# Unread products in three waits of TensorE, and an earlier copy of the first sums, between a retention layer and a routed feed-forward layer

### Which function is being tuned?

```python
x = x + retention(layernorm(x))           # qkv, rotation, decayed causal scores,
                                          # group norm, silu gate, projection
z      = (x - mean) * rsqrt(var + EPS) * ln_g + ln_b
z_sent = mean(z, axis=1)                  # over all 4096 rows of the sequence
z_bn   = (z_sent - bn_mean) * rsqrt(bn_var + EPS) * bn_g + bn_b
probs  = softmax(z_bn @ Wr + br); idx = argmax(probs); gate = probs[idx]
h = relu(z @ W_down[idx] + b_down[idx])   # 1024 -> 64
y = h @ W_up[idx] + b_up[idx]             # 64 -> 1024
x = x + y * gate
```

### Which lines change?

A helper issues n matmuls of the identity with a slice of a weight tile (128x128 by 128x512, bf16) into PO[0], which nobody reads before it is written again. It is called at five places of TensorE's list: 4 after the first sums, 2 after every second of `ty(5)`, `ty(7)`, `ty(9)`, 4 after `ty(10)`, 4 ahead of the second y product, 5 ahead of the first. On VectorE, the copy of the first sums moves ahead of the wait for the last tile's root, and one normalisation (`norm2(13)`) moves behind both.

```diff
+            def keep_busy(n):
+                for _ in range(n):
+                    E.matmul(PO[0][:], ident[:], wp_sb[:, 15, 0:512], start=True, stop=True)
...
             E.matmul(PS[:, 8:9], ones, nsum, start=True, stop=True).then_inc(S["zs0_mm"], 1)
+            keep_busy(4)
             E.wait_ge(S["zs0"], 1)
...
             for t in range(4, N_PRE):
                 ty(t)
+                if t % 2 == 1:
+                    keep_busy(2)
+            keep_busy(4)
             E.wait_ge(S["wd_in"], 16)
...
                     if m < 2:
+                        if m == 1:
+                            keep_busy(4)
                         E.wait_ge(S["bum"], m + 1)
...
                     h_mm(g + 1)
+                if g == 0:
+                    keep_busy(5)
                 for t in tiles:
...
             E.tensor_scalar(a2t[:], mv2[:, 1:2], 1.0 + EPS, EPS * EPS, ALU.mult, ALU.add
                             ).then_inc(S["a2t"], 1)
-            norm2(13)
+            E.wait_ge(S["zs0_mm"], 1)
+            E.tensor_copy(sm[:, 16:25], PS[:, 0:9]).then_inc(S["zs0"], 1)
             E.wait_ge(S["a2r"], NT)
             E.tensor_scalar(na_t[:, NT - 1:NT], mv2[:, 0:1], a_t[:, NT - 1:NT], -1.0, ALU.mult, ALU.mult
                             ).then_inc(S["a2"], 1)
-            E.wait_ge(S["zs0_mm"], 1)
-            E.tensor_copy(sm[:, 16:25], PS[:, 0:9]).then_inc(S["zs0"], 1)
+            norm2(13)
             norm2(16)
```

### Where does the old version spend its time?

How to read it: one execution, slowest core, us unless ns; L and a number is a source line. 1 busy time by engine, 2 the same in 40 slices (tenths; PEclk the granted TensorE clock), 3 DMA queues, 4 the chain that set the end, 5 groups by cost and what they waited for, 6 DMA issues and landing times.

```text
span 1112.9 us, 20008 instructions; the slowest of 8 cores (1108.6 to 1112.9 us)
## 1 busy us (share of the span) xinstructions
PE 1061.9 (95%) x5934; PEld 547.3 (49%) x5934; DVE 738.0 (66%) x1834; ACT 403.8 (36%) x736; POOL 178.7 (16%) x267
## 2 busy tenths in 40 slices
PE   3879998999999999999999999999999999999795
PEld 1335554444455545544444554555444455455673
DVE  3345666676776666676767766666777777667676
ACT  2344433333333333333233333333333333337673
POOL 5011101111111111011111111111111111111240
PEclk9999999999999999999999999999999999999788
DMA  9999433454543433344444334343444443339478
GB/s 180 188 184 164 86 102 79 105 105 105 105 88 93 95 73 90 92 99 105 105 105 99 88 92 88 80 96 86 105 105 105 105 98 85 75 88 324 158 293 313
DMA packets 171815, 134.35 MB, mean 121 GB/s; under 512 B 146110, under 2 KB 146238, under 8 KB 169664
## 3 DMA queue, kind: packets, MB, share of 16 engines
q1 hardware_dynamic: 167904, 112.49, 40.2%
q0 software_dynamic: 3376, 20.46, 10.5%
q10 hardware_dynamic: 432, 0.14, 0.1%
HBM read 82.98 MB, written 31.46 MB: 103 GB/s over the span
## 4 chain that ended last, share of the span: by engine, by line
PE 87%; DMA 7%; DVE 2%; issue 1%; POOL 1%; DVEq 0%; ACT 0%; POOLq 0%; ACTq 0%
PE PA L528 55%; PE PA L548 18%; DMA w_sb<-wqkvg 6%; PE PO L624 2%; PE PO L610 2%; PE PO L613 2%; PE PS L597 1%; PE PT L584 1%; PE PA L801 1%; PE PA L821 1%; PE PT L558 1%; PE PO L821 1%; PE PS L801 1%; DMA x<-x 0%; POOL grs L415 0%
## 5 line engine op out<-in xcount | busy, mean ns | idle before, releaser
L528 PE MATMUL PA<-w_sb,zT 128*128 128x512 bf16 x2976 | 695.4, 380 | 3.2 <-DVE x L946 1.9
L528 PEld LDWEIGHTS PA<-w_sb,zT 128*128 128x128 bf16 x2976 | 288.4, 98 | 295.3 <-issue 6.8
L548 PE MATMUL PA<-wp_sb,aog 128*128 128x512 bf16 x992 | 219.3, 379 | 0.0
L1282 ACT ACTIVATE v_sb<-PA,dneg 128x256 bf16<-128x256 f32 x124 | 58.9, 475 | 331.2 <-PE PA L528 331.2
L988 DVE TENSOR_TENSOR sT<-PS,mask 128x512 bf16<-128x512 f32 x64 | 44.2, 691 | 172.8 <-PE PS L597 172.8
L548 PEld LDWEIGHTS PA<-wp_sb,aog 128*128 128x128 bf16 x992 | 97.0, 98 | 110.6
L1289 ACT ACTIVATE gate<-PA 128x512 bf16<-128x512 f32 x124 | 74.1, 597 | 141.3 <-PE PA L528 141.3
L916 DVE BATCH_NORM_STATS2 gst<-aog 128x6 f32<-128x256 bf16 x120 | 51.1, 426 | 80.5 <-ACT aog L1300 80.5
L981 DVE SCALAR_TENSOR_TENSOR U<-U,dc,PO 128x256 bf16<-128x256 bf16 x240 | 99.3, 475 | 2.0 <-PE PO L624 1.7
L1300 ACT ACTIVATE aog<-PO 128x512 bf16<-128x512 f32 x120 | 70.8, 592 | 0.8 <-PE PO L613 0.8
L931 DVE TENSOR_SCALAR aog<-aog,gmv,grs 128x256 bf16<-128x256 bf16 x240 | 64.1, 340 | 1.7 <-POOL grs L415 1.7
(11 more groups left out here) (255 smaller groups left out, 958.1 us busy)
## 6 DMA issues: line engine op xcount, KB each, us to landing
x<-x SPq DMA_DIRECT2D x29, 512.0 KB, 4.1
xp<-x SPq DMA_DIRECT2D x28, 512.0 KB, 2.9
w_sb<-wqkvg POOLq DMA_DIRECT2D x12, 1024.0 KB, 41.5
w_sb<-xp SPq DMA_DIRECT2D x24, 512.0 KB, 13.2
out<-w_sb SPq DMA_DIRECT2D x24, 512.0 KB, 4.2
tabq<-tabs SPq DMA_DIRECT2D x29, 256.0 KB, 3.2
tabk<-tabs SPq DMA_DIRECT2D x29, 256.0 KB, 3.4
wp_sb<-wproj POOLq DMA_DIRECT2D x4, 1024.0 KB, 15.3
```

What stands on the lines that cost most here:

```text
L528: mm = E.matmul(PA[n % 3][:], zT_of(t)[:, k * 128:(k + 1) * 128], w_sb[:, nb, k, :], start=(k == 0), stop=(k == KF - 1))
L548: mm = E.matmul(PA[n % 3][:], g, wp_sb[:, vt, h * 512:(h + 1) * 512], start=(vt == 0), stop=(vt == 15))
L1282: E.activation(v_of(t)[:, h * 256:(h + 1) * 256], PA[n % 3][:, 0:256], AF.Copy, scale=dneg[:, h:h + 1])
```

### How long did it take before?

| what | before |
|---|---|
| median of 3 runs | 1110.51 us (1110.01 to 1111.89) |
| the profiled execution's own time; span of its slowest core (4) | 1114.45 us; 1112.9 us |
| spans of all cores; mean granted TensorE clock | 1108.6 to 1112.9 us; 0.982 to 0.987 |
| PE, DVE, ACT, POOL busy | 95%, 66%, 36%, 16% of the span |
| granted clock in 1030-1035, 1035-1040, 1040-1045, 1045-1050 | 1.00, 0.74, 0.50, 0.74 |
| granted clock in 1050-1055, 1055-1060, 1060-1065, 1065-1070 | 0.95, 0.50, 0.53, 1.00 |
| DMA in 1055-1060, 1060-1065, 1065-1070 | 105, 210, 267 GB/s |
| DMA in 1070-1075, 1080-1085, 1090-1095 | 363, 334, 333 GB/s (share 0.90, 0.92, 1.01) |
| stores of the output | 16.78 MB, issued 1056.62 to 1104 us, 2.6 to 8.7 us to landing |

### What did the forecast say?

The engine-to-engine chain between attention and output rows, with TensorE at half clock, was taken as the bound: some 3 us plus some 4 us, 7 together, cut to 6 by the stores' limit, for 1104.5 us, range 1101.5 to 1108.5.

### What happened to the run time?

The edit hardly moved the run time (-0.41%).

| | before | after |
|---|---|---|
| median of 6 runs | 1110.64 us (1109.49 to 1111.89) | 1105.81 us (1104.57 to 1108.13) |
| ratio | | 0.9959, 95% interval 0.9945 to 0.9973 |
| profiled execution: own time; span of the slowest core | 1114.45 us; 1112.9 us (core 4) | 1108.13 us; 1106.6 us (core 0) |
| spans of the cores; mean granted clock | 1108.6 to 1112.9 us; 0.982 to 0.987 | 1100.1 to 1106.6 us; 0.988 to 0.994 |

The account below looks back on a forecast made before the run.

Parts of the forecast that it names:

- TensorE can start about 0.9 us sooner.: At the last tile's sums: the copy, moved ahead of the root, ends TensorE's 2.16 us idle wait about 0.9 us sooner.
- Four unread products bridge most of the wait: After the first sums: they fill TensorE's wait; if the clock holds, 1.6 us there, about 0.6 us more by the transposes.
- The other unread products should fit inside waits that stay.: Ahead of the expert's row fetch: the remaining unread products should fit in TensorE's remaining waits; no size given.
- At full clock this ramp is some 4 us shorter.: Around the first y products: the clock stays low until about 1064.7; at full clock some 4 us shorter.
- The stream of stores then runs into its own limit: Output stream: 16.78 MB at 330 to 360 GB/s needs about 48 us after the first store; 6 of 7 us survive.
- the two terms: The gate's stretch, row fetch issued some 3 us earlier, and the ramp, some 4 us shorter; 7 us together.
- The rival: the clock falls all the same, for 1112 us.: Fillers too short; at half clock they delay the fetch and first y by 1 to 2 us; chance of slower 0.03.

### Why was the prediction right in direction and range, and its gain 1.2 us too large?

The forecast was 1104.5 us, 6 us less than before, in a range of 1101.5 to 1108.5; measured were 1105.81 us, 4.8 us less, ratio 0.9959 (0.9945 to 0.9973).

**The main cause.** The gain has two parts of about the same size, and each was measured alone. VectorE's new order (first sums copied out ahead of the wait for the root, one normalisation moved behind both) gave 2.9 us by itself (ratio 0.9974, interval 0.9963 to 0.9984). The nine unread products around the first y gave 2.7 us by themselves (0.9976, 0.9967 to 0.9986): the clock, which had fallen there on all eight cores before, stayed full on seven. Multiplied, the two give 0.9950, within the interval of the whole change. The other fourteen unread products, ahead of the last tile's sums and of the expert's rows, gave nothing that can be measured: order and fourteen together 0.9976, order alone 0.9974. The fourteen without the order were not run.

**"TensorE can start about 0.9 us sooner."** Right in mechanism, too small: the last tile's sums start 2.84 us after the first sums (those of the 31 tiles ahead) instead of 4.28, 1.44 us sooner. The forecast took the root's arrival as given. But the moved normalisation had been running on VectorE beside GpSimd's root, and without it the root takes 0.55 instead of 1.09 us on every core; that is the other half microsecond. The copy and the normalisation were not moved one at a time.

**Four unread products bridge most of the wait, and if the clock holds, that gives 1.6 us in the last tile's sums and 0.6 by the transposes.** This step failed. The products filled the wait, and on six of the eight cores the clock fell to 0.50 all the same before the expert's index was out, on core 0 inside the sums with TensorE busy without a gap (they took 3.09 us; 16 such products at full clock take 1.90). With the order alone, which leaves 0.67 us of idle time and no product in it, the clock fell on all eight, but the first y comes 17.77 us after the first sums, against 17.45 and 17.89 us in the two kernels with the fourteen products and the order. The stretch from the first sums to the first y gave 2.5 us (19.96 to 17.45) where 3 were forecast: nearly the right size by luck, since the order alone gives 2.2 of it, where the forecast had put 0.9 on the order and the rest on the clock.

**"The other unread products should fit inside waits that stay."** Only where the clock is high. On core 1 the ten products ahead of the expert's rows ran partly at 1.2 GHz and held TensorE 1.24 us beyond the moment when VectorE had taken up the rows. Without these ten the kernel took 1106.19 us (0.9953): cores whose clock had fallen lost less, while on the three where it had held it fell in the wait for the rows (2.73 to 3.21 us) and they lost ahead of the first y.

**"At full clock this ramp is some 4 us shorter."** The ramp is the first h and y products, up to the clock's return. Right in mechanism, mis-sized: the way from the first y to the last addition became 2.85 us shorter (48.45 to 45.60). After the change all eight cores need 45.6 us from the first y to the last addition, so the price of the low clock is what each took above that before. The forecast had read the slowest core, which took 49.96 us, 4.4 above; the other cores took 47.23 to 49.85, because the clock comes back at a different place on each, and the median was 48.45.

**The stream of stores then runs into its own limit, which costs 1 of the 7 us.** The limit is there, but it took none of the gain. The kernel before took 56.3 us from its first store to the end, where the forecast's limit asks for 48, so the stores were not full all the way. From the last addition to the end it is 9.02 us before and 8.88 after, and storing only every second tile shortens that by 6 us in both kernels (to 3.02 and 3.04); with half of the stores the change is worth 4.6 us by the medians (1.2 to 6.8 by the intervals), against 4.8. So the two terms were too large together (7 against 2.5 + 2.85 = 5.35 us by the medians over the cores), and a discount with a wrong reason brought the sum closer. The time counts the slowest core: in the profiled executions first sums to end fell from 78.78 us on core 4 to 73.99 on core 0, 4.8 us.

**The rival: the clock falls all the same, for 1112 us.** Half of it came true: the clock fell. The time did not follow, since the order paid for that stretch without the clock.

What stays open: what the fourteen products would give if the clock held on all cores. One profiled execution suggests about 1 us (with half of the stores, which come later, six of the eight cores kept the full clock past the index, and the median from first sums to first y was 16.64 us), but from one execution to the next the clock falls on other cores, and no run controlled that.

### What carries over to other kernels?

Move what stands ahead of a short chain first, and fill the wait that is left second: here one reordering on VectorE made the kernel 2.9 us faster, and fourteen filler products on top of it gave nothing measurable. Filler products paid here right ahead of dense work that otherwise started at half clock (nine of them, 2.7 us), and are a risk ahead of a fetch whose landing they may outlast at half clock. Size a clock loss over all cores, against the time that the same stretch takes at full clock, and not from the slowest core's rows.

### What did the runs show of the hardware?

- TensorE's clock can fall without any idle time: on core 0 after the change it was 1.00 in 1034 to 1035, 0.92 in 1035 to 1036 and 0.50 from there, while TensorE went from four unread products straight into the last tile's sums. From execution to execution and from core to core the place differs. Full clock up to the index was held on two cores of eight in the profiled execution after the change, on six in that with half of the stores. The Trainium skill's page "TensorE: Matmul & The Clock Gate" (section "What's actually happening") says of the count of slow products at a kernel's start that it is "run-variable"; the traces here show it of the place of the fall.
- GpSimd's root of 128 values takes 1.09 us while VectorE normalises a 128x1024 tile and 0.55 us while it does not, on all eight cores, in the three traces with the old order and the five with the new one. The Trainium skill, "SBUF — State Buffer" (section "SBUF: two separate sides"), describes a pair of ports that VectorE and GpSimd share and that one of them holds alone for a whole instruction; the longer time beside the normalisation is in line with it, but no run here shows which mode VectorE's instruction used.
- With all eight cores storing, the DMA engines of core 0 after the change carry 333 to 365 GB/s in the stretches from 1060 to 1095. The Trainium skill, "HBM Reference" (section "Specifications (TRN2)"), gives about 358 GB/s as a core's share when both cores of a pair stream; the trace of this core agrees. The even cores' tails are longer than the odd cores' (after the change 9.2 to 10.3 us against 7.8 to 8.5); no run here shows why.
